# One block of a token tower on eight cores: order of the last sub-chunk, the third bound, the last softmax and a router step

## The diff under test

TensorE runs the last sub-chunk ahead of the second Gram products; ScalarE evacuates sub-chunks earlier in its order and makes the high parts of the weights later. The third bound's matmul moves behind the values of the third tile. In the last group the exponentials, reciprocals and normalising of each batch entry wait for each of two parts (four heads' first rows; the rest), and half an output tile runs ahead of the wait for the second entry's probabilities. The output factor and the centring of the router weights move from behind the third tile's values to the second group.

```diff
@@ -376,6 +376,11 @@
         ACT_SQUARES_AFTER = {("R0", 1): (0,), ("R0", QPG): (2,), ("A", 1, 2): (4,), ("A", 1, 3): (6,)}
         DVE_SQUARES_AFTER = {("A", 1, 2): (5,), ("A", 1, 3): (7,)}
 
+        def by_part(g, b2, part):
+
+
+            return 2 * g + b2 + 1 if g < NKV - 1 else 2 * g + 2 * b2 + part + 1
+
         def store_products(queue, n):
             k, m = divmod(n, SUBS)
             queue.wait_ge(s_made, COPIES * (n + 1))
@@ -568,10 +573,10 @@
 
             def turn_probs(g, between=()):
                 for b2 in range(2):
-                    pe.wait_ge(probs, 2 * g + b2 + 1)
                     if b2 == 1:
                         for j, heads in between:
                             output_group(g - 1, j, heads)
+                    pe.wait_ge(probs, 2 * g + b2 + 1)
                     b = take(("T", g, b2))
                     for h in range(QPG):
                         mm = pe.transpose(b[:, h * P:(h + 1) * P], P0[:, b2, h, :], ident)
@@ -646,15 +651,14 @@
             pe.wait_ge(re_made, 1)
             bound(0)
             for n in range(NSUB):
-                if n == NSUB - 1:
-                    for c in (2, 3):
-                        pe.wait_ge(w_in[c], 16)
-                    pe.wait_ge(sin_made, NSUB)
-                    gram(gram_bank[1], row_blocks(row_end(1), row_end(NKV - 1))).then_inc(gram_full, 1)
                 ssm(n, range(BLK // 2))
                 if n + 3 < NSUB:
                     wrapped_phases(n + 3)
                 ssm(n, range(BLK // 2, BLK))
+            for c in (2, 3):
+                pe.wait_ge(w_in[c], 16)
+            pe.wait_ge(sin_made, NSUB)
+            gram(gram_bank[1], row_blocks(row_end(1), row_end(NKV - 1))).then_inc(gram_full, 1)
             xx(0)
             xx(1)
             pe.wait_ge(r_in, 48)
@@ -689,8 +693,8 @@
                         output_group(g - 1, TT - 1, range(QPG // 2))
                 turn_probs(g, [(TT - 1, range(QPG // 2, QPG))] if g == NKV - 1 else ())
                 if g == 0:
+                    values(2)
                     bound(2)
-                    values(2)
                 for t in range(BATCH):
                     attend(g, t)
                 if 0 < g < NKV - 1:
@@ -855,19 +859,20 @@
             square_second_rows()
             sine_values(3)
             store_sub(0)
-            high_weights(0)
             sine_values(4)
             store_sub(1)
+            store_sub(2)
             sine_values(5)
-            store_sub(2)
             store_sub(3)
-            for n in range(1, 5):
+            for n in range(3):
                 high_weights(n)
             store_sub(4)
+            high_weights(3)
+            high_weights(4)
             act.preload_act_table(ACT.Exp)
+            store_sub(5)
             for task in TASKS[0:2]:
                 high_part(task)
-            store_sub(5)
 
             def high_parts(tasks_):
                 for task in tasks_:
@@ -885,8 +890,11 @@
             high_parts(TASKS[2:INDEX[("S", 0, 0, 0)]])
             for g in range(NKV):
                 for b2 in range(2):
-                    act.wait_ge(neg_max, 2 * g + b2 + 1)
+                    act.wait_ge(neg_max, by_part(g, b2, 0))
                     for i in range(6):
+                        if i == QPG and g == NKV - 1:
+                            e.then_inc(exps, 1)
+                            act.wait_ge(neg_max, by_part(g, b2, 1))
                         t = P0[:, b2, i, :] if i < QPG else P1[:, i - QPG, b2, :]
                         e = act.activation(t, t, ACT.Exp, bias=nmx[:, b2, i:i + 1], scale=alpha[:, min(g, 1):min(g, 1) + 1],
                                            accum_out=sums[:, b2, i:i + 1])
@@ -968,8 +976,10 @@
 
             def normalise(g):
                 for b2 in range(2):
-                    pool.wait_ge(recips, 2 * g + b2 + 1)
+                    pool.wait_ge(recips, by_part(g, b2, 0))
                     pool.tensor_tensor(P0[:, b2], P0[:, b2], rec[:, b2, 0:QPG].unsqueeze(2).broadcast_to([P, QPG, S0]), ALU.mult)
+                    if g == NKV - 1:
+                        pool.wait_ge(recips, by_part(g, b2, 1))
                     r1 = rec[:, b2, QPG:6].unsqueeze(2)
                     pool.tensor_tensor(P1[:, :, b2, 0:S0], P1[:, :, b2, 0:S0], r1.broadcast_to([P, 2, S0]), ALU.mult)
                     pool.tensor_tensor(P2[:, :, b2], P1[:, :, b2, S0:SEQ], r1.broadcast_to([P, 2, S1]), ALU.mult).then_inc(probs, 1)
@@ -1154,13 +1164,20 @@
                             o, s, m, c = P1[:, i, b2, :], b[:, i * SEQ:(i + 1) * SEQ], mask1, QPG + i
                         ins = dve.tensor_tensor_reduce(o, s, m, 1.0, -3e38, ALU.add, ALU.max, mx[:, b2, c:c + 1])
                     ins.then_inc(free, 1)
-                dve.wait_ge(free, INDEX[("S", g, b2, 1)] + 1)
-                a = min(g, 1)
-                dve.tensor_scalar(nmx[:, b2, :], mx[:, b2, :], minus_alpha[:, a:a + 1], None, ALU.mult, ALU.bypass).then_inc(neg_max, 1)
+                    if g == NKV - 1:
+                        heads = (slice(0, QPG), slice(QPG, 6))[r2]
+                        dve.wait_ge(free, INDEX[task] + 1)
+                        dve.tensor_scalar(nmx[:, b2, heads], mx[:, b2, heads], minus_alpha[:, 1:2], None,
+                                          ALU.mult, ALU.bypass).then_inc(neg_max, 1)
+                if g < NKV - 1:
+                    dve.wait_ge(free, INDEX[("S", g, b2, 1)] + 1)
+                    a = min(g, 1)
+                    dve.tensor_scalar(nmx[:, b2, :], mx[:, b2, :], minus_alpha[:, a:a + 1], None, ALU.mult, ALU.bypass).then_inc(neg_max, 1)
 
             def reciprocals(g, b2):
-                dve.wait_ge(exps, 2 * g + b2 + 1)
-                dve.reciprocal(rec[:, b2, :], sums[:, b2, :]).then_inc(recips, 1)
+                for part, heads in enumerate((slice(0, QPG), slice(QPG, 6)) if g == NKV - 1 else (slice(0, 6),)):
+                    dve.wait_ge(exps, by_part(g, b2, part))
+                    dve.reciprocal(rec[:, b2, heads], sums[:, b2, heads]).then_inc(recips, 1)
 
             dve.wait_ge(logs_in, 16)
 
@@ -1266,6 +1283,12 @@
             scale(1)
             low_weights(3)
 
+            def centre_router():
+
+                dve.wait_ge(router_summed, 1)
+                dve.scalar_tensor_tensor(out=rw_centred[:, :, :], in0=router_sum.unsqueeze(1).broadcast_to([P, KT, EXPERTS]),
+                                         scalar=-1.0 / HID, in1=rw[:, :, :], op0=ALU.mult, op1=ALU.add).then_inc(router_centred, 1)
+
             def low_parts(tasks_):
                 for task in tasks_:
                     low_part(task)
@@ -1275,10 +1298,6 @@
                         norm(2)
                     if task == ("V", 2):
                         scale(2)
-                        output_factor()
-                        dve.wait_ge(router_summed, 1)
-                        dve.scalar_tensor_tensor(out=rw_centred[:, :, :], in0=router_sum.unsqueeze(1).broadcast_to([P, KT, EXPERTS]),
-                                                 scalar=-1.0 / HID, in1=rw[:, :, :], op0=ALU.mult, op1=ALU.add).then_inc(router_centred, 1)
                     if task in SPLIT_AFTER:
                         kind, n = SPLIT_AFTER[task]
                         low_weights(n) if kind == "rows" else low_output_weights(n)
@@ -1305,6 +1324,9 @@
                 if g == 0:
                     for n in (1, 3):
                         square_output_weights(n)
+                elif g == 1:
+                    output_factor()
+                    centre_router()
                 reciprocals(g, 1)
                 low_parts(TASKS[INDEX[("S", g, 1, 1)] + 1:INDEX[("D", g, 2 * BATCH - 1)] + 1])
```

## What the kernel has to compute

```python
# x: (16, 192, 64, 2). State-space mixing, attention with 4 key groups, router of 64 experts.
V = jnp.exp(dtA[:, :, None] * ell)                       # dtA = A * dt, 192 x 64 modes, ell = 0..511
h = (2.0 * jnp.einsum('chn,hnl->chl', C, V).real)        # C = B * x * (exp(dtA) - 1) / A
...
a = _layernorm(h)
qkv = jnp.einsum('bsh,ph->bsp', a, weight_qkv)           # 16 query heads, 4 key and value heads, D = 128
scores = jnp.where(causal, jnp.einsum('bgqst,btgd->...', q, k) * scale, min)   # (written short)
out = softmax(scores) @ v
h = h + jnp.einsum('bse,he->bsh', out, weight_proj)
...
logits = layernorm(h) @ router_weight.T + router_bias
topk_w, topk_idx = jax.lax.top_k(softmax(logits), 8)
h = h + flat * topk_w.sum(-1) + (topk_w @ expert_bias[topk_idx])
```

## Where the time went without the edit

| what | value |
|---|---|
| time, median of 3 runs | 178.61 us (177.88 to 180.29) |
| profiled execution | 178.06 us, span 175.9 us on core 5 |
| granted TensorE clock, core 5 | 0.980 |
| busy: PE, DVE, ACT, POOL | 150.3, 135.6, 114.6, 55.4 us |
| chain that ended last | PE 43%, DVE 23%, ACT 15%, DMA 8%, POOL 4% |
| last input of the last sub-chunk (DVE L1247) | starts 44.72, takes 0.69 us |
| last sub-chunk on PE, first x transposes | from 47.94 us, at 50.00 us |
| PE idle ahead of L624, L543, L524 | 1.5, 0.3, 0.8 us |

### Its profile

How to read it: one execution, slowest core, us unless ns; L and a number is a source line. 1 busy time by engine, 2 the same in 40 slices (tenths; PEclk the granted TensorE clock), 3 DMA queues, 4 the chain that set the end, 5 groups by cost and what they waited for, 6 DMA issues and landing times.

```text
span 175.9 us, 3666 instructions; the slowest of 8 cores (174.7 to 175.9 us)
## 1 busy us (share of the span) xinstructions
PE 150.3 (85%) x1358; PEld 99.1 (56%) x1358; DVE 135.6 (77%) x389; ACT 114.6 (65%) x261; POOL 55.4 (31%) x76
## 2 busy tenths in 40 slices
PE   0066959975999979999899999999999997899991
PEld 0013747765988639666456656476546753545750
DVE  2999999999589883999989896677656492357763
ACT  3089796997943248799598982489916497421460
POOL 2540298999130010068000190001700007101381
PEclk9999999998799999999999999999999999999996
DMA  5999993134422059920000000000000000000005
GB/s 86 297 281 332 332 317 115 34 63 91 72 44 56 17 207 264 380 108 0 0 4 0 0 0 4 0 2 2 4 0 0 0 4 0 0 0 0 4 0 179
DMA packets 9569, 14.50 MB, mean 82 GB/s; under 512 B 6928, under 2 KB 7440, under 8 KB 8528
## 3 DMA queue, kind: packets, MB, share of 16 engines
q1 hardware_dynamic: 9296, 14.01, 26.8%
q10 hardware_dynamic: 256, 0.26, 0.5%
HBM read 12.70 MB, written 1.57 MB: 81 GB/s over the span
## 4 chain that ended last, share of the span: by engine, by line
PE 43%; DVE 23%; ACT 15%; DMA 8%; POOL 4%; issue 4%; SPq 0%; DVEq 0%; ACTq 0%; POOLq 0%
PE four L624 14%; PE four L543 11%; PE four L524 5%; DMA H<-ssm_out 5%; ACT P L891 3%; ACT S L785 3%; DVE P L1155 2%; DVE oT L1113 2%; DMA ssm_out<-S 2%; PE four L596 2%; ACT w_arena L797 2%; PE four L711 2%; DVE qT L1134 2%; ACT cosine L773 1%; ACT cosine L771 1%
## 5 line engine op out<-in xcount | busy, mean ns | idle before, releaser
L543 PE MATMUL four<-xT,w_arena 128*128 128x384 f16 (+2 forms) x300 | 40.1, 294 | 0.3 <-DVE xT L1134 0.3
L543 PEld LDWEIGHTS four<-xT,w_arena 128*128 128x128 f16 x300 | 26.8, 98 | 12.7 <-DVE xT L1134 0.6
L624 PE MATMUL four<-wp_arena,oT 128*128 128x512 f16 x144 | 32.6, 379 | 1.5 <-POOL P L975 1.5
L972 POOL TENSOR_TENSOR P<-P,rec 128x512 f32<-128x512 f32 x8 | 9.2, 1150 | 68.0 <-DVE rec L1163 68.0
L891 ACT ACTIVATE P<-P,nmx,alpha 128x128 f32<-128x128 f32 (+1 forms) x48 | 23.8, 499 | 1.0 <-DVE nmx L1159 0.8
L624 PEld LDWEIGHTS four<-wp_arena,oT 128*128 128x128 f16 x144 | 13.9, 98 | 17.3 <-POOL P L975 1.7
L463 PE MATMUL four<-cosine,cp_re 64*64 64x64 f32 x192 | 14.9, 257 | 3.8 <-POOL cp_im L962 3.8
L463 PEld LDWEIGHTS four<-cosine,cp_re 64*64 64x64 f32 x192 | 13.3, 160 | 5.5 <-issue 3.2
L1119 DVE SCALAR_TENSOR_TENSOR w_arena<-w_arena,w_scale 128x1024 f16<-128x1024 f32 (+2 forms) x12 | 16.0, 1344 | 0.4 <-ACT w_arena L797 0.4
L1134 DVE SCALAR_TENSOR_TENSOR PT<-four,PT 128x512 f16<-128x512 f32 (+1 forms) x16 | 9.0, 617 | 8.9 <-ACT PT L827 8.9
L827 ACT ACTIVATE PT<-four 128x512 f16<-128x512 f32 (+1 forms) x16 | 7.6, 546 | 12.1 <-PE four L577 12.1
(11 more groups left out here) (179 smaller groups left out, 302.2 us busy)
## 6 DMA issues: line engine op xcount, KB each, us to landing
wp_arena<-in_wp SPq DMA_DIRECT2D x4, 1024.0 KB, 11.3
w_arena<-in_wq SPq DMA_DIRECT2D x3, 1280.0 KB, 21.1
w_arena<-in_wq SPq DMA_DIRECT2D x1, 2304.0 KB, 14.1
ssm_out<-S SPq DMA_DIRECT2D x10, 64.0 KB, 1.8
H<-ssm_out SPq DMA_DIRECT2D x4, 128.0 KB, 3.4
out<-z SPq DMA_DIRECT2D x2, 256.0 KB, 2.1
tab<-in_phase_constants SPq DMA_DIRECT2D x1, 384.0 KB, 6.5
par<-in_par SPq DMA_DIRECT2D x1, 336.0 KB, 5.0
```

The costliest lines, as they stand in the source:

```text
L543: mm = pe.matmul(b[:, 0:cols.stop - cols.start], w_parts[:, row, l, k, :], xT[:, r, k, cols], start=(l + r + k == 0), stop=(l == 1 and k = ...
L624: mm = pe.matmul(acc[j][:, :], oT[:, l, h, j * P:(j + 1) * P], wp[:, g * QPG + h, r, :], start=(g == 0 and h == 0 and c == 0), stop=(g == ...
```

## Timing with the edit

The kernel now needs 0.57% less time.

| | before | after |
|---|---|---|
| time, median of 20 runs | 179.94 us | 178.43 us |
| profiled execution, span of the slowest core | 178.06, 175.9 us | 178.44, 176.3 us |
| fastest core of the profiled execution | 174.7 us | 173.7 us |

The ratio is 0.9943, 95% interval 0.9918 to 0.9969: faster by 0.6%, about 1.0 us (the medians are 1.5 us apart).

The account below looks back on a forecast made before the run. Behind the state-space part TensorE was taken as the bound, so its waits were priced: 0.5, 1.0 and 1.1 us sum to 2.6, less a little for returning waits, 2.4 from 178.6; predicted 176.1 us, range 174.7 to 177.5.

Parts of the forecast that it names:

- Last sub-chunk ahead of the Gram products: Early part on TensorE: first x transposes 0.2 to 0.4 us later, third tile ready before VectorE asks; net gain 0.5 us.
- 0.90 us wait: TensorE's wait ahead of the third x transposes, said to go mostly because the last sub-chunk's evacuation ends about 2 us sooner.
- the way to the other side: Sixth sines behind the third store on ScalarE delay the last sub-chunk, costing some 2.5 us more than is gained: 179.2 us.
- Third bound behind the third tile's values: The values fill TensorE's 0.69 us wait for nrm; gain 1.0 us together with the router part and output factor moved.
- Router part and output factor moved: Off VectorE, oT low parts come about 0.7 us sooner and the 0.40 us wait ahead of the scores goes.
- Last group: Half output tile fills the 1.51 us wait for P's second half; 0.4 us of wait stays, gain 1.1 us.
- The base: The 178.6 us from which the forecast gain of 2.4 us was subtracted.

## Afterwards

### Why the prediction was wrong

**The measured outcome and its main cause.** The kernel is 0.6% faster (ratio 0.9943, about 1.0 us), 178.43 us, where I had said 176.1 with 177.5 at most. The gain comes from the later parts (the third bound's matmul behind the third tile's values, the router steps moved to the second group, the last group's softmax in two parts with half an output tile ahead of a wait; the last group gives 1.06 us of it): from the transposes of the third token tile to the end every core is about 1.7 us shorter (112.81 to 111.09 us in the mean). The early part (last sub-chunk ahead of the Gram products, ScalarE's new order), from which I expected 0.5 us, gives nothing in the slowest core. The changed kernel with both early orders put back took 178.86 us beside 180.31 before (ratio 0.9928, interval 0.9898 to 0.9959), on a chip on which the whole change took 178.56 (0.9900, interval 0.9866 to 0.9933). Over their executions the slowest core's span was 176.45 us with the early part and 176.73 without, a difference that these runs do not resolve; the mean core's was 174.95 against 174.49.

**Last sub-chunk ahead of the Gram products: wrong in the size, and in what it does to the slowest core.** I said it costs 0.2 to 0.4 us ahead of the first x transposes (those of normalised H) and saves most of a 0.90 us wait ahead of the third. The third tile is indeed awaited no more. In a core whose last input is not late and whose last sub-chunk runs at full clock, the cost is 0.4 us (first x transposes 24.96 us after the first sub-chunk's matmuls begin, 24.52 before, core 4). The 0.90 us were a wait of the one profiled core; core 4 had none there, and from the first to the third x transposes it went only from 12.72 to 12.65 us. So in that core the term was -0.4 and not +0.5 us. To the third x transposes the profiled core had needed 38.4 us, the seven others 36.9 to 37.4; in the changed kernel four cores need 37.5 to 38.1 and the other four 39.0 to 40.1.

**What I left out of the sum: the clock.** In the old order the Gram products fill the time in which TensorE awaits the last sub-chunk's input. In the new one TensorE idles there, 3.02 us in the slowest profiled core, and last sub-chunk and Gram products stand behind each other after it. The granted clock stood at half (0.50) in parts of 21 to 38 us in most cores, and again between 42 and 51 us in many. Two chains reach the end of the part only in the new orders:
- ScalarE makes the sixth sines behind the evacuation of the third sub-chunk, which waits for TensorE. I had named this as the way to the other side, with 179.2 us, and put nothing of it into the sum. The last input came 21.7 to 22.0 us after the first matmuls in 11 of 40 profiled cores with ScalarE's new order, and in none of 40 with the old one (20.45 to 20.50 in all). In nine of the eleven the rows show half clock without a break until 36.5 to 37.5 us; in the other two they show none there, but the matmuls of that stretch are as slow. Four cores with ScalarE's old order had half clock as long and their input at 20.5 us all the same.
- With TensorE's new order the last sub-chunk took 3.6 to 3.9 us after its input in 14 of 40 cores, 2.24 to 2.54 in the others. Ten of the fourteen are cores with a late input. With ScalarE's old order put back alone, two cores still lost it and had their x transposes at 27.06 and 26.80 us; with TensorE's order put back alone, one core had them at 26.53. With both orders new it was up to 28.0 us, with both old 25.45 at most.

**Why the slowest core is no slower for it.** With TensorE's old order the half clock falls elsewhere: in 3 of 40 profiled cores it met the first projections, and first to third x transposes took 14.5 to 15.0 us instead of 12 to 13.5. In none of the 40 cores with the new order. From the first matmuls to the third x transposes these three need 39.9 to 40.2 us, as much as the cores that the new orders delay most (up to 40.5). One core in eight is enough to set the time. The loss moved from one stretch to another; that the two weigh about the same in the slowest core is measured on one chip, and why the clock falls where it does stays open. The Trainium skill (TensorE: Matmul & The Clock Gate, Part 1) says that the activity windows are free-running, so that one kernel meets a change of clock at other places from run to run. The cores of one execution agree: in the changed kernel's profile the second stretch of half clock began at 42.5 us in core 0, 43.5 in core 3, 46.7 in core 2 and 47.7 in core 6.

**Third bound behind the third tile's values: half of it.** I took the whole 0.69 us that TensorE waited for the bound's sums (nrm) as gained. In its place came a wait of 0.44 us for the bank that the low part of the next keys (kT) frees; transposes to scores went from 7.97 to 7.63 us. It was 0.34 us.

**Router part and output factor moved: right.** The wait inside the next scores, 0.39 us, is gone; from the first score to the next projection it is 0.33 us less (3.01 to 2.68).

**Last group: right in the size, not in the place of the wait.** I said 1.1 us of 1.5, since the split softmax adds small steps on VectorE while GpSimd starts no sooner, and 0.4 us would stay ahead of the second transposes. It is 1.06 us from the scores to the second transposes (12.66 to 11.60). The half tile alone brings 1.31 us (11.35), and the split takes 0.25 back: GpSimd started 7.65 us after the scores where it had started at 7.16. The wait that stays is ahead of the first transposes, 0.69 us instead of 0.20; ahead of the second ones there is none.

**The base.** I subtracted from 178.6 us, the median of three runs; the median of twenty is 179.94. That alone is 1.3 of the 2.3 us of the miss. (178.6 less my 2.4 is 176.2, not 176.1.) The terms as measured in core 4, -0.37 + 0.34 + 0.33 + 1.06, sum to 1.4 us instead of 2.4, and 179.94 less that is 178.5. That this meets 178.43 is partly luck: the early part's time alone differs by 2.6 us among the changed kernel's cores, and the ratios say 1.0 us here and 1.8 on the last chip. The later terms alone are 1.73 us and nearly alike in all cores; without the early part the mean core was 1.51 us shorter than before (174.49 against 176.00).

### What to carry to other kernels

Before an order is changed ahead of a join, look at the same stretch in all cores, with the granted clock beside it: a wait that only the profiled core has is no gain for the kernel, and work that fills a wait is not free to move. Ask of each evacuation that is moved up what it waits for in the worst core, and what stands behind it. Where the cores' spans differ by more than a change brings, cut them at a point that all share: here the stretch behind the third x transposes agreed to 0.15 us among the eight cores of the changed kernel and showed a gain that the spans hid. A removed wait ends at the next one: look for the second-latest release, here the ring bank, before its full length is counted.

### What the runs showed of the hardware

The place of the half clock differs within one execution: of eight cores with the same program, core 7 of the changed kernel without its early part took 8.56 us for the sixty first projections and core 3 took 6.99, and their spans were 176.5 and 173.1 us. Core 7's granted clock was 0.50 from 52 to 56 us. Here a chain of the other engines took on TensorE's clock as soon as it waited for TensorE: the last input of the state-space sums came at 20.5 us in every core as long as ScalarE made the sixth sines ahead of its wait for TensorE, and at 21.7 to 22.0 in 11 of 40 when it made them behind. The span of the slowest of eight cores lies 1.5 to 2.2 us over the mean of the cores in the kernel before, the changed one and the one without its early part, as much as the change itself brings (1.0 us on one chip, 1.8 on another).
